# Moving three side products from the ring of turn banks into the banks of the logits

## What was changed

Norm, projection and flip leave the ring and write parts of three banks of `ps_lg`. They have a count of their own, `side_full` and `side_out`. Before one of them TensorE waits until VectorE has copied the last logits of the next round's tiles, and until the last side product of its kind is copied out. The first logits of the round after stand at place 9 instead of 8 and wait for all side products written up to then. Flip moves from place 9 to place 8, on ScalarE too. Forms, q, wh and the destination product stay in the ring.

```diff
+        ring, side, side_upto = {}, {}, {}
+        SIDE = {"norm": ps_lg[:, 0, 0:512], "out": ps_lg[:, 0, 512:CH], "flip": ps_lg[:, 1, 0:512]}
...
-            if g >= 3 and n == 1 and s == 9:
+            if g >= 3 and n == 1 and s == 8:
                 yield ("flip", G - 3, 0)
...
-                        ring[key] = len(ring)
+                        book = side if key[0] in SIDE else ring
+                        book[key] = len(book)
+                side_upto[n_, g_] = len(side)
...
             def norm_out(G):
-                use = ring["norm", G, 0]
-                act.wait_ge(tp_full, use + 1)
-                sc.copy(xn_t[:], ps_tp[:, use % 2, :]).then_inc(tp_out, 1)
+                act.wait_ge(side_full, side["norm", G, 0] + 1)
+                sc.copy(xn_t[:], SIDE["norm"]).then_inc(side_out, 1)
...
                 if j == 0 and half == 0:
                     pe.wait_ge(q_load[g % 2], 32 * (NP // 2 * n + g // 2 + 1))
+                if j == 0 and half == 0 and (n or g >= 4):
+                    pe.wait_ge(side_out, side_upto[n, g - 2] if g >= 2 else side_upto[0, NP + 1])
...
+            def side_bank(what, G, n, g):
+                pe.wait_ge(lg_copied, 2 * tile_no(n, min(g + 1, NP - 1), 1) + 2)
+                if (what, G - 1, 0) in side:
+                    pe.wait_ge(side_out, side[what, G - 1, 0] + 1)
+                return SIDE[what]
...
             def norm(G):
                 n, f = G // NP, G % NP
-                bank = free_bank(ring["norm", G, 0])
+                bank = side_bank("norm", G, n, f + 2)
...
             def project(G):
                 n, f = G // NP, G % NP
-                bank = free_bank(ring["out", G, 0])
-                pe.wait_ge(tp_out, ring["norm", G, 0] + 1)
+                bank = side_bank("out", G, n, f + 2)
+                pe.wait_ge(side_out, side["norm", G, 0] + 1)
...
             def flip(G):
-                bank = free_bank(ring["flip", G, 0])
+                bank = side_bank("flip", G, 1, G % NP + 3)
...
-                        if g + 2 < NP and s == 8:
+                        if g + 2 < NP and s == 9:
                             logits(n, g + 2, 0, 0)
```

## What the kernel has to compute

```python
h = maximum(layernorm(x), 0)
R = adj + eye;  R = R / R.sum(-1);  Xf = Xa = h;  Z = 0
for n in range(2):
    logits = (Xa @ W1.T @ W2.T) @ (Xa @ W3.T).T
    A = top_p(softmax(logits), 0.9);  A = A / A.sum(-1)
    Xf = R @ Xf;  Xa = A @ Xa
    Z = Z + Xf @ U1[n].T + Xa @ U2[n].T
x = x + layernorm(h + Z) * ln_g + ln_b
h = maximum(layernorm(x), 0)                       # second layer: masked softmax attention
Wh = h @ W
e = leaky_relu((Wh @ a[:128])[:, None] + (Wh @ a[128:])[None, :], 0.2)
return x + softmax(where((adj > 0) | eye, e, -9e15)) @ Wh
```

## Where the time went without the edit

| what | value |
|---|---|
| median of 3 runs | 2550.38 us |
| profiled execution, its own time | 2553.14 us |
| span in the profile | 2551.3 us |
| TensorE matmuls busy | 2041.6 us (80%) |
| VectorE busy | 2050.3 us (80%) |
| ScalarE busy | 1852.5 us (73%) |
| GpSimd busy | 772.4 us (30%) |
| mean granted clock of TensorE | 0.911 |
| chain that ended last | PE 33%, DVE 23%, ACT 18%, issue 11%, DVEq 9% |

### Its profile

The page is one execution under the profiler, slowest core; times in us unless marked ns, Lnnn a source line. Parts: engine busy times, 40 slices in busy tenths (PEclk is TensorE's granted clock), DMA queues, the critical chain, the costliest instruction groups (busy, mean ns, idle before and its releaser), DMA issues.

```text
span 2551.3 us, 44283 instructions
## 1 busy us (share of the span) xinstructions
PE 2041.6 (80%) x15407; PEld 1788.0 (70%) x15407; DVE 2050.3 (80%) x3882; ACT 1852.5 (73%) x2915; POOL 772.4 (30%) x1545
## 2 busy tenths in 40 slices
PE   6389999999899993487887786868488882899898
PEld 3168877888787891276776676767377881888888
DVE  4798888888888803988798888888988744999996
ACT  3978888788877637999877797878389621666665
POOL 3243233232433202433444343423244301111110
PEclk9689999999999996699988898989799895999999
DMA  3012222222222341022333332332133336455451
GB/s 95 4 53 91 95 93 90 83 95 92 86 91 89 101 134 27 4 87 75 74 58 77 73 82 59 68 86 62 35 79 83 104 79 202 178 196 186 176 198 57
DMA packets 77104, 235.89 MB, mean 92 GB/s; under 512 B 11424, under 2 KB 56352, under 8 KB 56352
## 3 DMA queue, kind: packets, MB, share of 16 engines
q1 hardware_dynamic: 76080, 232.50, 30.5%
q10 hardware_dynamic: 752, 0.16, 0.0%
HBM read 220.30 MB, written 12.34 MB: 91 GB/s over the span
## 4 chain that ended last, share of the span: by engine, by line
PE 33%; DVE 23%; ACT 18%; issue 11%; DVEq 9%; ACTq 3%; DMA 2%; SPq 0%; POOL 0%; POOLq 0%
PE ps_lg L1506 5%; PE ps_tp L1550 4%; PE ps_r L1560 4%; PE ps_r L1575 4%; PE ps_a L1575 4%; ACT unread L782 4%; PE ps_a L1560 4%; ACT e_ring L749 3%; DVE cand L1172 3%; DVEq L1418 3%; DVE e_ring L1408 3%; DVE w_buf L1165 3%; DVE e_ring L1087 3%; DVEq L1234 2%; PE ps_r L1710 2%
## 5 line engine op out<-in xcount | busy, mean ns | idle before, releaser
L854 ACT COPY at_ring<-ps_tp 128x512 f32<-128x512 f32 x512 | 288.8, 579 | 296.2 <-PE ps_tp L1550 291.7
L1506 PE MATMUL ps_lg<-k_t,q_cur 64*128 64x512 f32 x1024 | 291.5, 693 | 195.4 <-DVE e_ring L1087 188.9
L782 ACT ACTIVATE unread<-e_ring,minus,rate 128x4096 uint8<-128x4096 f32 x108 | 410.6, 3802 | 4.6
L1550 PE MATMUL ps_tp<-ident,e_ring 128*128 128x128 f32 x1728 | 280.8, 288 | 114.4 <-ACT at_ring L854 114.1
L1087 DVE TENSOR_SCALAR_CACHE_REDUCE e_ring<-ps_lg 128x2048 f32<-128x2048 f32 x108 | 247.5, 2292 | 122.5 <-PE ps_lg L1506 118.3
L1172 DVE MAX8 cand<-w_buf 128x8 f32<-128x256 f32 x1024 | 340.1, 411 | 0.1
L1550 PEld LDWEIGHTS ps_tp<-ident,e_ring 128*128 128x128 f32 x1728 | 207.4, 147 | 184.3 <-ACT at_ring L854 137.3
L573 POOL TENSOR_SCALAR tgt<-zrow 128x1 f32<-128x1 f32 x64 | 128.5, 2008 | 609.4 <-ACT e_ring L749 487.2
L1506 PEld LDWEIGHTS ps_lg<-k_t,q_cur 64*128 64x128 f32 x1024 | 98.4, 206 | 299.0 <-DVE e_ring L1087 194.4
L1165 DVE SCALAR_TENSOR_TENSOR w_buf<-e_ring,hi 128x4096 f32<-128x4096 f32 x54 | 242.2, 4485 | 68.5 <-ACT hi L845 60.4
L1291 DVE SCALAR_TENSOR_TENSOR e_ring<-e_ring,vst 128x4096 f32<-128x4096 f32 x43 | 191.3, 4482 | 20.7 <-issue 20.7
(11 more groups left out here) (363 smaller groups left out, 4897.1 us busy)
## 6 DMA issues: line engine op xcount, KB each, us to landing
adj_ring<-in_adjt SPq DMA_DIRECT2D x128, 1024.0 KB, 5.1
e_ring<-in_adj SPq DMA_DIRECT2D x16, 2048.0 KB, 7.9
adj_ring<-in_adj SPq DMA_DIRECT2D x16, 2048.0 KB, 7.6
q_cur<-q_scratch SPq DMA_DIRECT2D x64, 64.0 KB, 2.5
e_ring<-in_x SPq DMA_DIRECT2D x4, 512.0 KB, 6.8
z_scratch<-z_out SPq DMA_DIRECT2D x16, 128.0 KB, 1.8
k_t<-z_scratch SPq DMA_DIRECT2D x16, 128.0 KB, 2.1
k_t<-in_x SPq DMA_DIRECT2D x16, 128.0 KB, 2.3
```

Of the source, the lines that this page charges most:

```text
L782: sc.activation(unread[:], exps_of(T), (ACT.Relu, ACT.Sign)[kind], bias=minus1[:], scale=rate[:, k:k + 1], accum_out=sums[:, k, kind:kind ...
L854: sc.copy(at_ring[:, i % 4, :], ps_tp[:, use % 2, :]).then_inc(tp_out, 1)
L1506: mm = t_.matmul(ps_lg[:, u, 512 * c:512 * c + 512], q_cur[rows, g % 2, P * j:P * j + P], k_t[rows, col:col + 512], start=True, stop=True)
L1550: mm = t_.transpose(bank[:, P * i:P * i + P], exps_of(T)[:, P * blk:P * blk + P], ident[:])
```

## Timing with the edit

About level: a run takes 0.26% less time than it did.

| | before | after |
|---|---|---|
| median, same chip | 2549.74 us (2545.72 to 2553.14, 10 runs) | 2543.09 us (2540.8 to 2546.57, 10 runs) |
| ratio | | 0.9974, 95% interval 0.9964 to 0.9984 |
| span in the profile | 2551.3 us | 2542.8 us |

The change is faster by 6.65 us, where 40 us were forecast; the range of 2482 to 2540 us misses the time by 3 us. Three lines of the page after follow: span, busy times, chain that ended last.

A forecast was written before the change was run, and what follows sets the result against it. Between the steps' ends no engine alone was taken to set the time, but waits among TensorE, ScalarE and VectorE. Savings of 59 + 20 = 79 us of TensorE's waiting, half counted (40 us), gave 2511 us, range 2482 to 2540.

The forecast's parts named there:

- 79 us less waiting of TensorE: Both steps, 14 rounds each: 59 us from the second step plus 20 us from the first, of TensorE's waiting.
- the wait behind norm falls from 4.81 to about 2.6 us: Second step, TensorE's turn after norm: the other bank gives one chunk more of slack, 2.2 us a round.
- the one behind flip from 3 to about 1: Second step, turn after flip: flip one place earlier puts its copy ahead of the probe, 2.0 us a round.
- the later logits let ScalarE begin its probe 1.4 us sooner in the first step: First step, q still in the ring: logits one place later start ScalarE's probe about 1.4 us sooner each round.
- the term of 20 us: First step: 1.4 us a round over 14 rounds, counted as 20 us of TensorE's waiting.
- the new wait for VectorE's copy of the logits is met: The new wait for VectorE's copy of logits should cost nothing, as that copy comes early in the round.
- half of the gain reaches the end: Of 79 us, 40 us counted: VectorE waited 4.68 us in such a round, but rounds with open rows are VectorE's.
- The way to slower: ScalarE waits for flip before its probe, TensorE at logits: 1 us net loss in 28 rounds, 2578 us; slower 0.07.

## Review

### Why the direction was right and the size wrong

**The main cause.** The forecast counted 79 us less waiting of TensorE and took half of it as time; the traces show about 10 us less waiting. TensorE's waits for ScalarE, which does its work in a fixed order, mostly moved to other places: in the stretch of the first step they were 40.4 us before and 40.6 us after, in the second step 130.6 us (112.4 ahead of turns, 10.8 at norm, 7.4 at the forms) against 120.6 us (80.5, 11.4, 7.6, and new ones of 13.2 at the logits and 7.9 at wh). What was won is another thing: ScalarE's idling between norm's copy and the border `hi` in the second step, 34.8 us before and 0.5 us after. One line won more without any bank: with the logits one place later alone the kernel took 2534.51 us, ratio 0.9933, against 2543.09 and, run again, 2541.09 us (0.9974 and 0.9966) of the whole change. Flip's move took back 5.65 us. So the direction was right by a path that the forecast did not have, in part by luck.

**The forecast that the wait behind norm falls from 4.81 to about 2.6 us and the one behind flip from 3 to about 1.** Right where it looked: 2.58 us and 0.83 us. The step that failed is the next one, which put both into the sum as waiting saved (2.2 + 2.0 us in each of 14 rounds, 59 us); the second step's waits fell by 10 us. ScalarE still had the same work between the same copies, so TensorE met it again at the next use of the ring: at wh it lost 1.23 us in the round before the change and 4.43 us after. Time could be had from norm's bank all the same: with it alone the kernel took 2536.05 us (2553.18 us before), and ScalarE's idling between norm's copy and `hi` fell from 34.8 to 7.0 us.

**The forecast that the later logits let ScalarE begin its probe 1.4 us sooner in the first step.** This step failed: the probe began 11.9 to 12.1 us behind norm's copy before and after, as ScalarE had no gap there. From norm's copy to the copy ahead of the turn behind q it ran without a wait, 15.94 us before and after. So a round of the first step is this run and TensorE's own 34.8 us, and the term of 20 us measured 1.4 us by VectorE's copies (eleven rounds, 577.6 to 576.2 us) and nothing from norm to norm (578.6 us). Three experiments bear this out. With the logits one place later and nothing else these rounds were 4.6 us shorter, but not by an earlier probe: the waits stood elsewhere, and the rounds of 36.4 us behind q were gone. With the logits at place 10 instead of 9 the wait ahead of them went, the wait behind q grew to 3.18 us, and norm to that turn kept its 17.0 to 17.2 us. With ScalarE's probe put behind q that stretch fell to 15.2 to 15.5 us, but 2.09 us were lost two places later and the time, 2545.07 us, did not improve.

The Trainium skill, "TensorE: Matmul & The Clock Gate", section "Architectural detail: the array is 16× 32×32, not 1× 128×128", says that ScalarE's queue is strictly first in, first out. This case's trace agrees: the copy that TensorE waits for starts at 749.28 us, when the probe from 745.48 us is done.

**The forecast that the new wait for VectorE's copy of the logits is met.** Right: in the trace after no row of norm, projection or flip waits for such a copy; the wait of the logits themselves for VectorE's copies was 99.6 us in the second step before and 101.7 us after.

**The forecast that half of the gain reaches the end, as VectorE waited 4.68 us for logits in such a round.** The path was another. VectorE's wait for logits grew in the second step (24.2 to 34.7 us); what shrank was its wait for the border `hi` that ScalarE makes (34.4 to 18.1 us), because ScalarE no longer idled for a turn that stood behind the logits or behind norm's wait. That idling can be ended only once: norm's bank alone gave 2536.05 us and the later logits alone 2534.51 us, both together 2538.42 us (before 2551 to 2553 us on those chips). And six rounds of the second step, 54 to 100 us each, kept their length to 0.1 us.

**The way to slower**, TensorE waiting at the logits for flip's copy: waits at the logits exist (13.2 us in 12 waits of the second step) but did not outweigh the rest, and most of them are not flip's. With flip alone put back into the ring at its old place the kernel took 2535.44 us beside 2541.09 us of the whole change on the same chip; 10.7 of 16.4 us of these waits stayed, and VectorE's wait for logits fell from 34.5 to 28.4 us. Shown is that flip's move costs this; how much of it is the longer wait at wh and how much the lower granted clock (0.912 over the profiled run of the whole change, 0.923 with flip put back) stays open. The projection's bank shows no effect: with norm's bank and the later logits the kernel took 14.8 us less than the kernel before, with the projection's bank besides 15.4 us less, on two chips.

### What to carry to other kernels

Before counting a wait for a copy as time to be won, look for a gap in the engine that copies: read its own rows from one of its waits to the next. Where they ran without a gap here, another bank or order moved the wait and did not end it. Count an idle stretch of the shared engine once, even when several edits would each end it. When a change has several edits, time each alone; here one line of the change gave more than all of it.

### What was not expected of the hardware

In these traces two short waits cost less than one of about their sum. With 1.25 and 1.68 us in a round of the first step, TensorE went from the turn behind q to the next norm in 34.8 us or 36.4 us, and with 2.17 and 0.60 us in 34.8 us in every round; with one wait of 3.18 us it took up to 37.7 us. In the 5 us behind that wait the granted clock was 0.50, and eight matmuls took 1.93 us instead of 1.06. The kernel with the logits at place 10 was 17 us slower than the change, and its eleven rounds of the first step took 598.0 us against 576.2 us. The order of stores and loads on one queue was the other surprise: moving a product by three places delayed a store ahead of the adjacency's loads, and TensorE then waited 89.1 us for these, where it waited 3.3 us in the change.
